# Attention part of a layer kernel: earlier query and key loads, a separate semaphore for values, first pass from slot 6, moves of the sums issued by ScalarE, scatters spread over more heads

## The diff under test

Constants: the first pass starts at slot 6 (was 8), loads at slot 1 (was 3), `row_back` comes two slots after its piece (was three) and is issued ahead of the `max_row` of the same slot; the product with the inverse on VectorE comes one slot earlier. The values have semaphores of their own (`lv0`, `lv1`), waited for at the first PV of a head. `ot_moves` goes from SyncE to ScalarE as it is. The fetch of the next expert weights goes from slot 7 to slot 6. GpSimd's scatters go only into slots without other GpSimd work: 14 in two heads, so over 10 heads. Some counters share one semaphore (`step_at`).

```diff
-        PV_LAG, ROW_LAG, BOUNCE_LAG, LOAD_FROM = 2, 1, 3, 3
-        S1_FROM = 8
+        PV_LAG, ROW_LAG, BOUNCE_LAG, LOAD_FROM = 2, 1, 2, 1
+        S1_FROM = 6
...
-        MUL_LAG, HI_LAG, LO_LAG, KEEP_LAG = (PV_LAG + d for d in (12, 14, 15, 17))
+        MUL_LAG, HI_LAG, LO_LAG, KEEP_LAG = (PV_LAG + d for d in (11, 14, 15, 17))
...
 (SyncE, heads: row_back's block now stands ahead of max_row's)
-                    hk = kk - MOVE_LAG
-                    if 0 <= hk and (hk < HPB * NU or more) and hk % NU in LAST:
-                        ot_moves(j * HPB + hk // NU, hk // NU % 2, LAST[hk % NU])
...
 (GpSimd)
+            FREE = [kk for kk in SPAN if kk % NU not in DIAG and kk % NU not in SPLIT
+                    and (kk - ADD_LAG) % NU != HEAD_END and (kk - LO_LAG) % NU != HEAD_END]
+            IDS_IN = -(-TOP * NT // len(FREE))
...
-            heads(0, True, SPAN, 0)
-            heads(1, True, SPAN, len(SPAN))
+            for it in range(IDS_IN):
+                heads(it, True, SPAN, it * len(FREE))
...
 (ScalarE)
-                    act.dma_start(v_sb[u], ...).then_inc(s[f"ld{u}"], 16)
+                    act.dma_start(v_sb[u], ...).then_inc(s[f"lv{u}"], 16)
...
-                if n == 8:
+                if n == 10:
                     act.wait_ge(s["stage_free"], count(it * 2 + u))
...
+            def ot_moves(hd, u, c):
+                o = ot[c % 2]
+                act.wait_ge(s["ot_done"], count(hd * NC + c + 1))
+                act.sem_inc(s["step_at"], 1)
+                if c == 0:
+                    act.wait_ge(s["mul_done"], count(hd - 1))
+                act.sem_inc(s["step_at"], 1)
+                for a in range(2):
+                    act.dma_start(pair[u][c:P:NC, a], o[2 * HD * a:2 * HD * a + HD, :]).then_inc(s[f"ot_out{c % 2}"], 16)
+                act.dma_start(den_dram[ds(hd, 1), :, c * CH:(c + 1) * CH].rearrange("o a q -> (o a) q"), o[HD:2 * HD + V1:2 * HD, :]
+                             ).then_inc(s[f"ot_out{c % 2}"], 16)
...
                     if kk < 2 * NU or more:
                         loads(it, kk, more)
+                    hk = kk - MOVE_LAG
+                    if 0 <= hk and (hk < 2 * NU or more) and hk % NU in LAST:
+                        ot_moves(it * 2 + hk // NU, hk // NU % 2, LAST[hk % NU])
...
 (TensorE)
                             pe.wait_ge(s["mask_done"], count((it * 2 + pu) * ND + DIAG[p_] + 1))
+                            if p_ == 0:
+                                pe.wait_ge(s[f"lv{pu % 2}"], count((it + pu // 2 + 1) * 16))
...
-            LOADS = 7 * 16
+            LOADS = 6 * 16
```

More of the change, by code:

```diff
@@ L207, in layer_kernel @@
             "k_ps kh_done kl_done vv_ps v_done lg_done dve_rows dve_gates x_out0 x_out1 q_out0 q_out1 k_out0 k_out1 v_out0 v_out1 "
-            "ld0 ld1 b_zero s1_ps s1_done mx_done row_at row_out0 row_out1 row_out2 row_out3 row_in0 row_in1 row_in2 row_in3 s2_ps exp_done pool_at mask_done "
-            "dveM dveN pv_done ot_done ot_out0 ot_out1 sum_done den_in rden_done inv_out inv_in mul_done o_hi_done o_lo_done o_out move_at load_at comb_out comb_in "
+            "ld0 ld1 b_zero s1_ps s1_done mx_done lv0 lv1 row_out0 row_out1 row_out2 row_out3 row_in0 row_in1 row_in2 row_in3 s2_ps exp_done step_at mask_done "
+            "dveM dveN pv_done ot_done ot_out0 ot_out1 sum_done den_in rden_done inv_out inv_in mul_done o_hi_done o_lo_done o_out comb_out comb_in "
             "counted cnt_ps cnt_done placed dveR id_zero id_done ids_in "
@@ L420, in max_row @@
                 sp.wait_ge(s["mx_done"], count(sh * NC + c + 1))
-                sp.sem_inc(s["row_at"], 1)
+                sp.sem_inc(s["step_at"], 1)
                 sp.dma_start(row_dram[ds(sh, 1), c].rearrange("o (r b i) -> (o b) r i", r=CT, i=TR), mxT[0:P:TR // CT, c, :]
@@ L446, in heads @@
                     hd, u = j * HPB + w, w % 2
[L447 to L451, removed]
                     hk = kk - BOUNCE_LAG
@@ L457, in heads @@
                                 row_back(j * HPB + w, w % 2, c)
+                    hk = kk - ROW_LAG
+                    if 0 <= hk and (hk < HPB * NU or more):
+                        for ahead, n in slot_pieces(hk % NU):
+                            if n in CHUNK_END and (hk // NU + ahead < HPB or more):
+                                max_row(j * HPB + hk // NU + ahead, (hk // NU + ahead) % 2, CHUNK_END[n])
                     w = kk // NU
-                    hk = kk - MOVE_LAG
-                    if 0 <= hk and (hk < HPB * NU or more) and hk % NU in LAST:
-                        ot_moves(j * HPB + hk // NU, hk // NU % 2, LAST[hk % NU])
                     hk = kk - DEN_LAG
@@ L466, in heads @@
                             sp.wait_ge(s[f"ot_out{par}"], count((hd + 1) * OT_OUT))
-                            sp.sem_inc(s["move_at"], 1)
+                            sp.sem_inc(s["step_at"], 1)
                         sp.wait_ge(s["rden_done"], count(hd))
-                        sp.sem_inc(s["move_at"], 1)
+                        sp.sem_inc(s["step_at"], 1)
                         sp.dma_start(den[:], den_dram[ds(hd, 1)].rearrange("o a (p f) -> p (o a) f", p=P)).then_inc(s["den_in"], 16)
@@ L594, in mask @@
                 pool.wait_ge(s["exp_done"], count(exps(it, kk)))
-                pool.sem_inc(s["pool_at"], 1)
+                pool.sem_inc(s["step_at"], 1)
                 both = probs[kk % 4][:, 0:2 * off].rearrange("p (a s) -> p a s", a=2)
@@ L626, in split @@
                     g.tensor_tensor(lo, stage, hi, ALU.subtract).then_inc(s["stage_free"], 1)
+            FREE = [kk for kk in SPAN if kk % NU not in DIAG and kk % NU not in SPLIT
+                    and (kk - ADD_LAG) % NU != HEAD_END and (kk - LO_LAG) % NU != HEAD_END]
+            IDS_IN = -(-TOP * NT // len(FREE))
             def heads(it, more, span, ids_from):
-                for n, kk in enumerate(span):
+                for kk in span:
                     if (kk < 2 * NU or more) and kk % NU in SPLIT:
@@ L639, in heads @@
                         low_part(it * 2 + hk // NU)
-                    if ids_from is not None and ids_from + n < TOP * NT:
-                        write_id(ids_from + n)
+                    if ids_from is not None and kk in FREE and ids_from + FREE.index(kk) < TOP * NT:
+                        write_id(ids_from + FREE.index(kk))
             pool.wait_ge(s["comb_out"], count(16))
             heads(0, True, LEAD, None)
-            heads(0, True, SPAN, 0)
-            heads(1, True, SPAN, len(SPAN))
-            assert 2 * len(SPAN) >= TOP * NT
+            for it in range(IDS_IN):
+                heads(it, True, SPAN, it * len(FREE))
             pool.wait_ge(s["id_done"], 16 * TOP * NT)
             pool.dma_start(ids[:], id_dram.rearrange("(p t) o -> p (t o)", p=P)).then_inc(s["ids_in"], 16)
-            with pool.Fori(2, BH // 2 - 1) as it:
+            with pool.Fori(IDS_IN, BH // 2 - 1) as it:
                 heads(it, True, SPAN, None)
@@ L769, in load_part @@
                 if n == 6:
-                    act.dma_start(v_sb[u], v_dram[ds(bh, 1), :, :, :].rearrange("o r j f -> (o r) j f")).then_inc(s[f"ld{u}"], 16)
+                    act.dma_start(v_sb[u], v_dram[ds(bh, 1), :, :, :].rearrange("o r j f -> (o r) j f")).then_inc(s[f"lv{u}"], 16)
                     return
@@ L781, in loads @@
                         load_part(it * 2 + u + 1, (u + 1) % 2, q)
-                if n == 8:
+                if n == 10:
                     act.wait_ge(s["stage_free"], count(it * 2 + u))
-                    act.sem_inc(s["load_at"], 1)
+                    act.sem_inc(s["step_at"], 1)
                     act.dma_start(stage, ew_v[:, ds(it * 2 + u, 1), :].rearrange("p n o -> p (n o)")).then_inc(s["stage_in"], 16)
```

## The computation

```python
xn = _layernorm(x)
# per head: c = layernorm(xh @ Wdkv^T); q_lat = xh @ (Wq @ Wuk^T)
scores = jnp.einsum('bhsl,bhtl->bhst', q_lat, c) * (1.0 / np.sqrt(L))
scores = jnp.where(tril, scores, -inf)
w = softmax(scores)
oh = jnp.einsum('bhst,bhtd->bhsd', w, v)
out = x + (oh @ Wo_h^T) @ Wo^T + bo + mean_of_top2(relu(xn @ expert_w + expert_b))
```

## Where the time went without the edit

| what | value |
|---|---|
| time, median of 3 (lowest, highest) | 1765.44 us (1760.6, 1765.54) |
| profiled execution: its time, its span | 1764.56 us, 1762.8 us |
| busy share of the span: TensorE, VectorE, ScalarE, GpSimd | 87%, 66%, 51%, 33% |
| TensorE busy, 340 to 420 us (scatters run here) | 66.54 of 80 us |
| TensorE busy, 420 to 840 us | 386.05 of 420 us |
| VectorE, ScalarE, GpSimd busy, 420 to 840 us | 306.03, 260.30, 116.83 us |
| granted clock, 420 to 1260 us | 1.00 |
| chain that ended last: TensorE, VectorE, DMA | 60%, 11%, 10% |

### Profiler output for the unedited kernel

The page is one execution under the profiler, slowest core; times in us unless marked ns, Lnnn a source line. Parts: engine busy times, 40 slices in busy tenths (PEclk is TensorE's granted clock), DMA queues, the critical chain, the costliest instruction groups (busy, mean ns, idle before and its releaser), DMA issues.

```text
span 1762.8 us, 44579 instructions
## 1 busy us (share of the span) xinstructions
PE 1540.5 (87%) x12544; PEld 853.2 (48%) x12545; DVE 1157.9 (66%) x2501; ACT 902.2 (51%) x1628; POOL 578.9 (33%) x780
## 2 busy tenths in 40 slices
PE   4888859788899999999999999899999689999777
PEld 2777844333444444444444444444444345555333
DVE  5777776666777777777777777777777334444356
ACT  1656635555566666666666666566666523333000
POOL 1433312666222222222222222222222243333553
PEclk8889978999999999999999999999999889999989
DMA  6467760222222322232223223222322165555687
GB/s 171 147 203 227 217 170 20 57 65 71 68 64 61 91 66 64 59 89 63 64 71 78 63 63 84 66 67 59 91 64 64 41 220 173 172 173 166 210 272 263
DMA packets 161354, 198.26 MB, mean 112 GB/s; under 512 B 45664, under 2 KB 94944, under 8 KB 160896
## 3 DMA queue, kind: packets, MB, share of 16 engines
q1 hardware_dynamic: 124096, 114.99, 22.1%
q10 hardware_dynamic: 24192, 46.72, 9.5%
q0 software_dynamic: 12992, 35.77, 6.9%
HBM read 109.13 MB, written 63.12 MB: 98 GB/s over the span
## 4 chain that ended last, share of the span: by engine, by line
PE 60%; DVE 11%; DMA 10%; issue 9%; SPq 4%; ACT 3%; ACTq 3%; DVEq 0%; POOL 0%; POOLq 0%
PE PS L1225 21%; PE PS L1278 20%; PE PS L1321 11%; DVE pm L1037 5%; DMA arena<-v_rows 4%; PE PS L1343 4%; ACTq L773 2%; DMA arena<-maxima_rows 2%; DMA arena<-in_x 2%; PE PS L1303 2%; SPq L422 1%; ACT arena L805 1%; DVE mx L1042 1%; SPq L412 1%; SPq L404 1%
## 5 line engine op out<-in xcount | busy, mean ns | idle before, releaser
L1037 DVE TENSOR_REDUCE pm<-PS 128x1 f32<-128x512 f32 (+3 forms) x1280 | 724.0, 604 | 295.6 <-PE PS L1225 285.0
L1225 PE MATMUL PS<-arena 97*64 97x512 f16 (+7 forms) x5120 | 725.9, 354 | 114.6 <-DVE pm L1037 42.7
L805 ACT ACTIVATE arena<-PS 128x512 f32<-128x512 f32 (+1 forms) x1152 | 610.7, 574 | 362.8 <-PE PS L1225 334.3
L1278 PE MATMUL PS<-arena 128*33 128x512 f32 (+3 forms) x2560 | 653.1, 534 | 0.1
L1225 PEld LDWEIGHTS PS<-arena 96*64 96x64 f16 (+1 forms) x5120 | 355.6, 110 | 478.3 <-issue 200.6
L598 POOL TENSOR_SCALAR_AFFINE_SELECT arena<-arena 128x256 f32<-128x256 f32 (+1 forms) x256 | 110.9, 433 | 642.8 <-ACT arena L805 640.7
L1278 PEld LDWEIGHTS PS<-arena 128*33 128x33 f32 x2560 | 167.7, 112 | 84.7 <-POOL arena L598 1.4
L1321 PE MATMUL PS<-w_hi,arena 128*128 x576 | 172.9, 382 | 0.3 <-issue 0.3
L1225 PE MATMUL PS<-later,deny 128*64 128x128 f16 x1024 | 165.3, 222 | 0.0
L824 ACT ACTIVATE arena<-PS 128x1024 f16<-128x1024 f32 x72 | 73.8, 1024 | 151.8 <-PE PS L1303 149.7
L1088 DVE SCALAR_TENSOR_TENSOR arena<-PS,eb_bc 128x512 f32<-128x512 f32 x72 | 49.8, 692 | 129.8 <-PE PS L1321 129.8
(11 more groups left out here) (172 smaller groups left out, 1311.6 us busy)
## 6 DMA issues: line engine op xcount, KB each, us to landing
expert_rows<-arena SPq DMA_DIRECT2D x72, 256.0 KB, 2.0
comb_hl<-arena SPq DMA_DIRECT2D x256, 64.0 KB
arena<-q_pieces ACTq DMA_DIRECT2D x96, 128.0 KB
arena<-k_pieces ACTq DMA_DIRECT2D x96, 128.0 KB
v_rows<-arena SPq DMA_DIRECT2D x8, 1056.0 KB, 6.9
arena<-v_rows ACTq DMA_DIRECT2D x32, 264.0 KB
arena<-in_x SPq DMA_DIRECT2D x8, 1024.0 KB, 7.2
xn_rows<-arena SPq DMA_DIRECT2D x16, 512.0 KB, 5.8
```

The source lines that it names most:

```text
L805: a.activation(probs[kk % 4][:, a_ * CH:a_ * CH + w], PS[:, s2_bank(k, x), 0:w], ACT.Exp, scale=SCALE).then_inc(s["exp_done"], 1)
L1037: v.reduce_max(pm[:, c, r, p:p + 1], PS[:, S1_BANK[n], 0:w], AX).then_inc(s["s1_done"], 1)
L1225: last = t.matmul(PS[h:h + P // 2, bank, cols], lhsT[:, h:h + P // 2], rhs, start=start, stop=stop)
L1278: last = t.matmul(PS[rows_, 6 + c % 2, CH - wds[a]:CH], v_sb[pu % 2][:, j + a, :], probs[pk % 4][:, a * off:a * off + wds[a]], start=p_ in ...
```

## Expected

TensorE was taken to bound the attention, busy 386.05 of 420 us. The sum was 1765 - 55 - 5 + 3 + 16 + 10 = 1734 us, range 1712 to 1762.

## Measured

Change in run time: +2.8%.

| | before | after |
|---|---|---|
| median of 8 runs (lowest, highest), us | 1763.82 (1760.12, 1766.15) | 1812.29 (1807.62, 1819.66) |
| span of the profiled execution, us | 1762.8 | 1801.3 |
| one head (first to last start of the copy of a head's result, by 31), us | 34.72 | 35.94 |

The ratio is 1.0277, with a 95% interval of 1.0256 to 1.0298: slower by 48 us, where 31 us less was forecast. The 1.22 us more per head make 39 us in 32 heads, and the two profiled executions differ by 38.5 us, so the loss lies in the attention.

What follows compares the result with a forecast made beforehand.

Steps and rivals of the forecast that it cites:

- its waits for the maxima rows and the values go: TensorE in the attention: waits for stored maxima and values, 41.4 us in 24 heads, should go; 55 us gained in 32.
- The 3 us for five more pieces ahead of the first head: Ahead of head 0: five more first-pass pieces were to cost about 3 us.
- The last keys keep the three slots that they have now.: Key loads in a head: the last keys, issued at slot 3 for slot 6, were to keep their three slots.
- What frees the maxima rows: Maxima made in slot 5, not 7; their way back no longer behind the next chunk's store or SyncE's moves.
- The scatters return 5 us: Where the scatters run, TensorE is busy 66.54 of 80 us, later 73.5; thinning them may return some 5 us.
- most of it fits: ScalarE's twelve new issues, about 5 us a head, mostly fit 10.5 us of waits; 0.5 us new TensorE waits, 16 us.
- The way to slower that the forecast did name: Issues hold up exps in every chunk; TensorE waits 2.5 us more a head, 80 us, about 1790 us; slower 0.11.
- A VectorE that has less slack: VectorE in the attention: less slack was to give back about 0.3 us a head, 10 us.

## Afterwards

### Why the prediction was wrong

The forecast was 1734 us, 31 us faster; the measured time was 1812.29 us, 2.8% slower. The main cause is that ScalarE issues the twelve transfers a head that move the chunks' sums. With those issues given back to SyncE and all else as changed, the kernel took 1703.92 us, 0.971 of the kernel before; with them alone added to the kernel before, it took 1837.02 us, 1.0467. They cost about 100 us in the changed kernel (1.0277 less 0.971, of 1764 us), more than the 51 us that the rest of the change gained.

- **TensorE bounds the attention, and its waits for the maxima rows and the values go (55 us gained).** Right. Both waits (41.4 us in 24 heads before) are absent from the trace after. With the moves on SyncE the rest of the change gained 51 us (1754.7 to 1703.92 us), where the forecast's other terms make 55 + 5 - 3 - 10 = 47 us. That these agree so well is partly luck, as the terms for the scatters and for VectorE (below) do not hold. The 3 us for five more pieces ahead of the first head stood on no row; with the moves on SyncE the copy of the first head's result starts at 332.7 us, before at 333.6, so no such cost shows.
- **"The last keys keep the three slots that they have now."** Not in the changed kernel: a chunk's moves stand between two key loads in ScalarE's list (618.91 to 620.85 us, the next key load at 621.15), and TensorE waits 16 times for keys between 420 and 1260 us, 4.1 us in all, where it did not before. With the moves on SyncE it does not either.
- **What frees the maxima rows.** The forecast named the earlier first pass, the order of SyncE's list and the moves taken out of it. The moves had no part: in the kernel before with them on ScalarE the wait stayed at 18.1 us in 20 heads, and in the changed kernel with them back on SyncE it was gone. In SyncE's list of the kernel before, the row came back only behind the store of the next chunk's maxima, which the new order undoes; whether the order or the earlier first pass frees it was not tried alone.
- **The scatters return 5 us.** Open, and likely less. Between 340 and 420 us TensorE is busy 74.10 of 80 us with the moves on SyncE and the scatters thinned, 66.54 before, but that stretch also has the other gains. And the thinned scatters run on for eight more heads, which the forecast left out: in that kernel TensorE is busy 183.30 of 200 us (92%) from 420 to 620 us, while they run, and 501.63 of 520 us (96%) from 660 to 1180 us, behind them; in the kernel before both stretches are at 92%. By these rows some 10 us are lost there, an estimate. The scatters were not tried alone.
- **The failed step: "most of it fits", 0.5 us of new waits a head, 16 us.** The term was priced by the loads, 0.36 us an issue and about 5 us for twelve. The moves take longer: 0.60 us by the median for the two of the sums and 0.57 us for the denominators', so 7.1 us a head. More than that, the sum compared a head's total with a head's idle time (10.5 us). An exp that follows the three issues of a chunk waits for all of them, 1.9 us in one piece, and TensorE, which has three banks for scores and two slots between an exp and its product, runs out of work before: it stood idle for up to 1.7 us at a time for an exp. With ScalarE still making the waits that stood ahead of the moves and SyncE issuing them, the kernel stayed at 0.9694 of the kernel before, so issuing is the cost and waiting is none. In place of the 16 us of the term, the issues cost about 100 us. The way to slower that the forecast did name (the issues hold up the exps in every chunk, 80 us) is what happened: TensorE waits 1.87 us a head for ScalarE, where that way had 2.5 us. Slower was given a chance of 0.11. The time named for it, 1790 us, leaves out the scatters, the first pieces and VectorE; with them the sum is 1798 us, and 1812.29 was measured. The trace of the kernel before had the issues of these very moves, on SyncE, at 0.56 and 0.59 us by the median, and this price was left unused.
- **"A VectorE that has less slack", 0.3 us a head, 10 us.** The size was off and the reason another. TensorE's waits for VectorE grew by 0.5 us a head, 16 us in 32 heads (24.6 us in 24.2 heads before, 35.0 us in 23.1 with the moves on SyncE). The shift of the first pass puts the end of the second chunk's maxima right where GpSimd splits an expert's weights, and VectorE's scaling of four numbers is held until a product of GpSimd ends, up to 2.50 us in place of 0.18. With the moves on SyncE, starting that split behind the maxima took the kernel from 0.971 to 0.9514 of the kernel before, 35 us; with the scaling folded away instead, it reached 0.9445. The Trainium skill, in "SBUF — State Buffer" (section "SBUF: two separate sides"), says that VectorE and GpSimd share a pair of ports, and that whichever starts first, a GpSimd instruction or one of VectorE that uses this pair, locks it for the whole instruction while the other fully blocks. The trace agrees: the 2.50 us end at 639.66 us, in the gap of GpSimd's products from 639.62 to 639.70 us. They also span the change from one product to the next at 638.6 us, so VectorE was not let in there.

The Trainium skill, in "DMA: Bandwidth & Descriptors" (section "Issuing engines are not separate DMA queues"), says that issuing from several engines saves only the sequencer's time to initiate a transfer, which is usually small beside the transfer. Here that time is the loss: 1.9 us a chunk of ScalarE's list, with nothing gained on SyncE that a run shows. SyncE waited 370.4 of the 840 us between 420 and 1260 us before (303.9 us for the maxima).

The sizes of the losses don't add up singly. TensorE's waits for ScalarE in the changed kernel, 43.6 us between 420 and 1260 us, make about 60 us in 32 heads, and giving the moves back returned 100 us. Of the other 40 us, about 8 are TensorE's other waits (for keys, for GpSimd, and slightly longer ones for VectorE: 41.9 us in 23.4 heads, against 35.6 us in 23.1 with the moves on SyncE). About 27 are busy time: 751.18 of 840 us, 32.1 us a head, against 723.93 of 760 us, 31.3 us a head. Of those the clock makes 5 us at the most: between 420 and 1180 us the changed kernel ran 10 us at a granted clock of 0.50, in three falls, the kernel with the moves on SyncE 3 us, in one. What else stretches TensorE's work is open. In the kernel before with the moves alone the clock was a larger part of the loss: it fell 15 times, each behind a wait of 2.0 to 2.4 us for an exp, for 58 us at 0.50, and some 37 of the 82 us are TensorE's longer busy time.

### What to carry to other kernels

Price a transfer's issue by the same transfer in the profile, and ask what stands behind it in that engine's list: a burst of issues counts by its length against the slack of the next instruction, not by its sum against the idle time of a stage. Here SyncE, which waits in order for others' results, could afford them, and ScalarE, which feeds the bounding engine, couldn't. Where the bounding engine's waits grow, look at its granted clock too: here its work got longer as well. When a schedule is shifted, look at which small VectorE instructions now run beside GpSimd's long ones; a group whose mean is well above its median (536 against 177 ns here) is a sign.

### What the runs showed of the hardware that was not expected

The issue of a transfer between two places in SBUF took 0.60 us by the median on ScalarE in the changed kernel and 0.57 us on SyncE with the moves put back, that of a load of queries 0.35 us. The exp behind three such issues started only when they had ended, 1.9 us later. The scaling from float32 to float16 between two places in SBUF was held for up to 2.50 us beside GpSimd, through the end of a scatter and two products; the reduction that writes the same float16 numbers was not (177 ns mean and 181 ns at most, over 128 instances in each of the two kernels that have it; one ran inside a product). Removing one such instruction per chunk and the hold with it brought 45 us, with 1704 us to begin with. With the moves alone added to the kernel before, the granted clock of TensorE went from 1.00 to 0.50 behind 15 of 20 waits of 2.0 to 2.4 us between 420 and 1180 us, and stayed there for 3.9 us in the mean; behind the kernel before's waits of at most 1.6 us it never fell there.
